# Six layers of windowed attention: norm chain in PSUM, one padded key buffer, six rotation tables, and new orders on all engines

**Profile.** How to read it: one execution, slowest core, us unless ns; L and a number is a source line. 1 busy time by engine, 2 the same in 40 slices (tenths; PEclk the granted TensorE clock), 3 DMA queues, 4 the chain that set the end, 5 groups by cost and what they waited for, 6 DMA issues and landing times. The chain is left out here.

```text
span 3731.8 us, 75598 instructions
## 1 busy us (share of the span) xinstructions
PE 3415.4 (92%) x30012; PEld 1688.8 (45%) x30012; DVE 2966.9 (80%) x3289; ACT 1832.7 (49%) x2692; POOL 2171.0 (58%) x1534
## 2 busy tenths in 40 slices
PE   5888876999999999999999999999999999999986
PEld 3222223445454545545454545545454545445443
DVE  6788847888888888888888888888888888888862
ACT  2577753454545445454545454454545454454532
POOL 2322225757666675757576666757676666667550
PEclk7899998999999999999999999999999999999998
DMA  6222132323232323333232323233332323232221
GB/s 203 72 51 59 34 99 65 72 65 73 69 78 68 81 60 71 72 80 75 63 75 68 75 69 81 63 69 75 80 76 60 77 65 77 70 79 65 65 50 46
DMA packets 178253, 270.37 MB, mean 72 GB/s; under 512 B 42480, under 2 KB 67184, under 8 KB 176240
## 3 DMA queue, kind: packets, MB, share of 16 engines
q1 hardware_dynamic: 174160, 251.10, 29.0%
q10 hardware_dynamic: 3744, 14.43, 1.1%
HBM read 44.49 MB, written 19.55 MB: 17 GB/s over the span
## 5 line engine op out<-in xcount | busy, mean ns | idle before, releaser
L1092 DVE SCALAR_TENSOR_TENSOR ly_prod<-ly_pj_ps,ly_few,ly_tables 128x1024 f32<-128x1024 f32 x768 | 955.9, 1271 | 225.3 <-ACT ly_sq L1219 220.4
L922 PE MATMUL ly_pj_ps<-ly_xs,ly_wqk 128*128 128x512 f32 x1536 | 804.0, 621 | 103.8 <-DVE ly_prod L1092 91.4
L1219 ACT ACTIVATE ly_sq<-ly_pj_ps 128x512 f32<-128x512 f32 x768 | 454.7, 600 | 883.9 <-PE ly_pj_ps L922 591.2
L1003 PE MATMUL ly_to_ps<-ly_u,ly_mvo 128*128 128x512 f32 x1536 | 725.3, 596 | 0.9 <-DVE x_all L1165 0.9
L1250 ACT COPY ly_u<-ly_pair_ps 128x1024 f32<-128x1024 f32 x384 | 373.8, 1013 | 396.2 <-PE ly_pair_ps L991 396.2
L1322 POOL TENSOR_TENSOR ly_sx<-ly_sx,ly_smax 128x1024 f32<-128x1024 f32 x192 | 365.2, 1902 | 239.7 <-DVE ly_smax L1132 239.6
L1317 POOL TENSOR_TENSOR ly_qr<-ly_prod 128x512 f32<-128x512 f32 x192 | 244.2, 1272 | 425.5 <-DVE ly_prod L1092 420.5
L922 PEld LDWEIGHTS ly_pj_ps<-ly_xs,ly_wqk 128*128 128x128 f32 x1536 | 261.5, 191 | 499.3 <-issue 271.7
L1334 POOL TENSOR_TENSOR ly_sx<-ly_sx,ly_rsum 128x1024 f32<-128x1024 f32 x192 | 363.2, 1902 | 166.8 <-DVE ly_rsum L1140 166.8
L1003 PEld LDWEIGHTS ly_to_ps<-ly_u,ly_mvo 128*128 128x128 f32 x1536 | 280.5, 190 | 310.2 <-issue 310.2
L991 PE MATMUL ly_pair_ps<-ly_pt,ly_xt 32*128 32x512 f32 x3072 | 389.0, 620 | 25.7 <-ACT ly_u L1250 12.8
(11 more groups left out here) (112 smaller groups left out, 4259.5 us busy)
## 6 DMA issues: line engine op xcount, KB each, us to landing
ly_qp<-ly_qr SPq DMA_DIRECT2D x768, 128.0 KB, 2.4
ly_kbd<-ly_kr SPq DMA_DIRECT2D x1536, 64.0 KB, 2.0
ga_parts_dram<-ga_parts SPq DMA_DIRECT2D x16, 384.0 KB, 2.3
ga_qs<-ga_parts_dram SPq DMA_DIRECT2D x96, 64.0 KB
ga_ks<-ga_parts_dram SPq DMA_DIRECT2D x96, 64.0 KB
ly_wqk<-in_wqk SPq DMA_DIRECT2D x24, 256.0 KB, 3.4
ly_mvo<-mvo_dram SPq DMA_DIRECT2D x6, 1024.0 KB, 5.3
mvo_dram<-ga_pt ACTq DMA_DIRECT2D x4, 1024.0 KB, 4.0
```

The source lines that it names most:

```text
L922: pe.matmul(pj_ps[:, j % 2, :], wqk[:, g, j % TILES, :], xs[:, n % 2, WIN:], start=True, stop=True).then_inc(proj_ready.sem, 1)
L1003: last = pe.matmul(to_ps[:], mvo[:, h, :], u[:, :, :, h, :].rearrange("p t c q -> p (t c) q"), start=(h == 0), stop=(h == LH - 1))
L1092: dve.scalar_tensor_tensor(prod[:, k], pj_ps[:, j % 2, :].unsqueeze(1).to_broadcast([P, 2, N]), gains[:, n // B, k:k + 1], tables[:, table ...
L1219: act.activation(sq[:, k, :], pj_ps[:, j % 2, :], ACT.Square).then_inc(sq_done.sem, 1)
```

**Timings so far.**

| what | value |
|---|---|
| time, median of 3 runs | 3736.9 us (3736.53 to 3740.85) |
| the profiled execution | 3733.54 us, span 3731.8 us |
| TensorE matmuls, busy | 3415.4 us (92%) |
| VectorE, busy | 2966.9 us (80%) |
| GpSimd, busy | 2171.0 us (58%) |
| ScalarE, busy | 1832.7 us (49%) |
| TensorE's granted clock, mean | 0.98 of full speed |

**Reference program.**

```python
def _layernorm(x): m, v = mean(x), var(x); return (x - m) / sqrt(v + 1e-5)

def reference(x, ...):                        # x: (8, 512, 128) f32
    xn = _layernorm(x)
    return x + global_attention(xn) + layers(xn)

def layers(x):                                # 6 layers, 16 heads of 64, window 32
    for i in range(6):
        x = attn_layer(shift_tokens(x), Wqkv[i], q_scale[i], k_scale[i], Wo[i]) + x
        x = ffn_layer(shift_tokens(x), ln_g[i], ln_b[i], W1[i], b1[i], W2[i], b2[i]) + x
    return x

def attn_layer(x, Wqkv, qs, ksc, Wo):
    q, k, v = heads(x @ Wqkv)
    q, k = l2norm(q) * qs, l2norm(k) * ksc
    q = q * cos * scale + rotate_half(q) * sin * scale
    k = k * cos / scale + rotate_half(k) * sin / scale
    # 16 windows of 32 queries, each against its own keys and those of the window before
    attn = softmax(where(mask, -max, 8 * q_window @ k_two_windows.T))
    return merge_heads(attn @ v_two_windows) @ Wo

def ffn_layer(x, g, bln, W1, b1, W2, b2):
    a, gate = split(layernorm(x) * g + bln) @ W1 + b1
    return (a * gelu(gate)) @ W2 + b2
```

**Patch.**

- The sums of squares stay in PSUM (`sq_sums`, a part of `nq_ps`) and so does the chain's scratch `rt`; the buffers `ss` and `rt` in SBUF go. In the chain, `y*y` and then `*x` become `y*x` and then `*y`. The next item's sums now wait for the end of the chain, not for its first step.
- One padded key buffer `kbd` instead of two: the copy of a group of keys waits for the scores of the group before.
- Six rotation tables instead of four, with signs in them, so that GpSimd makes both halves of a rotation with one addition of 128x1024 instead of a subtraction and an addition of 128x512.
- All five engines have new orders; an item passes through one body more (`x_5`).

Of the new orders the removed lines are cut:

```diff
...
     for i in range(3):
         eng.wait_ge(steps.sem, steps.at(batch, n + 3 * i + 1))
-        eng.scalar_tensor_tensor(t, y, 1.0, y, ALU.mult, ALU.mult).then_inc(steps.sem, 1)
+        eng.tensor_tensor(t, y, x, ALU.mult).then_inc(steps.sem, 1)
         eng.wait_ge(steps.sem, steps.at(batch, n + 3 * i + 2))
-        eng.scalar_tensor_tensor(t, t, -0.5, x, ALU.mult, ALU.mult).then_inc(steps.sem, 1)
+        eng.scalar_tensor_tensor(t, t, -0.5, y, ALU.mult, ALU.mult).then_inc(steps.sem, 1)
         eng.wait_ge(steps.sem, steps.at(batch, n + 3 * i + 3))
...
-        tables = sb("tables", [P, 4, N])
+        tables = sb("tables", [P, 6, N])
...
-        ss = sb("ss", [P, NRN])
-        rt = sb("rt", [P, NRN])
-        kbd = sb("kbd", [P, 2, 2, 2, WIN + N])
+        kbd = sb("kbd", [P, 2, 2, WIN + N])
...
+        sq_sums, rt = nq_ps[:, P:P + NRN], nq_ps[:, 272:272 + NRN]
...
-            for i in range(-1, ITEMS + 4):
-                body(i, known(i + 1), *(known(i - k) for k in range(5)))
+            for i in range(-1, ITEMS + 5):
+                body(i, known(i + 1), *(known(i - k) for k in range(6)))
...
             def keys(n, g):
-                if UNITS * n + g >= 2:
-                    sp.wait_ge(s_ready.sem, UNITS * n + g - 1)
+                if UNITS * n + g:
+                    sp.wait_ge(s_ready.sem, UNITS * n + g)
-                            sp.dma_start(kbd[dst:dst + 32, g % 2, p, z, WIN:], kr[src:src + 32, g, half]).then_inc(kbd_loaded[g % 2].sem, 16)
+                            sp.dma_start(kbd[dst:dst + 32, p, z, WIN:], kr[src:src + 32, g, half]).then_inc(kbd_loaded[g % 2].sem, 16)
...
+            def body(i, x_ahead, x_0, x_1, x_2, x_3, x_4, x_5):
+                if x_1 is not None: queries(x_1, 3)
+                if x_5 is not None: next_up(x_5)
+                if x_1 is not None: keys(x_1, 0); next_wqk(x_1, 3)
                 if x_0 is not None: queries(x_0, 0)
                 if x_1 is not None: keys(x_1, 1)
+                if x_0 is not None: queries(x_0, 1)
                 if x_1 is not None: keys(x_1, 2)
+                if x_3 is not None: next_mvo(x_3)
+                if x_0 is not None: queries(x_0, 2); next_wqk(x_0, 0)
                 if x_1 is not None: keys(x_1, 3)
+                if x_0 is not None: next_wqk(x_0, 1); next_wqk(x_0, 2)
...
             def square_sums(n, g):
-                    pe.wait_ge(steps.sem, steps.at(n - 1, 1))
+                    pe.wait_ge(steps.sem, steps.at(n - 1, STEPS))
...
             def sums_by_token(n):
                 pe.wait_ge(ns_copied.sem, ns_copied.at(n, 1))
-                    pe.wait_ge(steps.sem, steps.at(n - 1, 1))
-                pe.transpose(nq_ps[:, P:2 * P], nsum[:], ident[:]).then_inc(ss_ready.sem, 1)
+                    pe.wait_ge(steps.sem, steps.at(n - 1, STEPS))
+                pe.transpose(sq_sums[:, 0:P], nsum[:], ident[:]).then_inc(ss_ready.sem, 1)
             def variance(n):
                 pe.wait_ge(csq_done.sem, csq_done.at(n, 1))
-                pe.wait_ge(steps.sem, steps.at(n + LATE - 1, 1))
+                pe.wait_ge(steps.sem, steps.at(n + LATE - 1, STEPS))
-                    last = pe.matmul(nq_ps[:, 2 * P + t:2 * P + t + 1], csq[:, t * P:(t + 1) * P], mean, start=True, stop=True, skip_group_check=True)
+                    last = pe.matmul(sq_sums[:, P + t:P + t + 1], csq[:, t * P:(t + 1) * P], mean, start=True, stop=True, skip_group_check=True)
...
-                                             kbd[:, g % 2, p, :, WIN * w:WIN * w + SPAN], start=True, stop=True, skip_group_check=True)
+                                             kbd[:, p, :, WIN * w:WIN * w + SPAN], start=True, stop=True, skip_group_check=True)
...
+            def body(i, x_ahead, x_0, x_1, x_2, x_3, x_4, x_5):
                 if x_0 is not None: project(x_0, 0, 1)
+                if x_2 is not None: scores(x_2, 3)
+                if x_3 is not None: combine(x_3, 5)
+                if x_1 is not None: spread_norms(x_1, 0)
+                if x_3 is not None: combine(x_3, 6, 7, 8, 9)
                 if x_4 is not None: spread_rstd(x_4)
+                if x_3 is not None: combine(x_3, 10, 11)
+                if x_0 is not None: project(x_0, 2, 3)
+                if x_1 is not None: spread_norms(x_1, 1)
+                if x_3 is not None: combine(x_3, 12, 13)
                 if x_1 is not None: scores(x_1, 0)
                 if x_0 is not None: square_sums(x_0, 0)
+                if x_3 is not None: combine(x_3, 14, 15)
+                if x_0 is not None: project(x_0, 4)
+                if x_2 is not None: attend(x_2, 0)
+                if x_0 is not None: project(x_0, 5, 6)
+                if x_2 is not None: attend(x_2, 1)
+                if x_0 is not None: project(x_0, 7)
+                if x_4 is not None: up(x_4, 0)
+                if x_0 is not None: project(x_0, 8); square_sums(x_0, 1)
+                if x_2 is not None: attend(x_2, 2)
+                if x_0 is not None: project(x_0, 9)
+                if x_1 is not None: scores(x_1, 1)
+                if x_4 is not None: up(x_4, 1)
+                if x_1 is not None: spread_norms(x_1, 2)
+                if x_0 is not None: project(x_0, 10, 11)
                 if x_3 is not None: centred(x_3)
+                if x_0 is not None: square_sums(x_0, 2)
                 if x_2 is not None: attend(x_2, 3)
+                if x_0 is not None: project(x_0, 12, 13)
                 if x_4 is not None: up(x_4, 2)
+                if x_0 is not None: project(x_0, 14)
+                if x_1 is not None: scores(x_1, 2)
+                if x_0 is not None: project(x_0, 15)
+                if x_1 is not None: spread_norms(x_1, 3)
                 if x_4 is not None: down(x_4)
+                if x_0 is not None: square_sums(x_0, 3)
                 if x_1 is not None: token_transposes(x_1)
                 if x_0 is not None: sums_by_token(x_0)
                 if x_3 is not None: variance(x_3)
+                if x_2 is not None: combine(x_2, 0, 1, 2, 3, 4)
...
-                    table = 2 * (k // 2)
...
+                    table = 3 * (k // 2) + (0 if k % 2 else 1)
...
                     dve.wait_ge(ss_ready.sem, ss_ready.at(k, 1))
                     dve.wait_ge(var_ready.sem, var_ready.at(k - LATE, 1))
-                dve.scalar_tensor_tensor(ss[:, lo:hi], nq_ps[:, P + lo:P + hi], TINY, eps[:, lo:hi], ALU.max, ALU.add).then_inc(steps.sem, 1)
+                dve.scalar_tensor_tensor(sq_sums[:, lo:hi], sq_sums[:, lo:hi], TINY, eps[:, lo:hi], ALU.max, ALU.add).then_inc(steps.sem, 1)
                 dve.wait_ge(steps.sem, steps.at(k, 1))
-                rsqrt(dve, rn[:, k % 2, lo:hi], ss[:, lo:hi], rt[:, lo:hi], magic.to_broadcast([P, hi - lo]), steps, k, 1)
+                rsqrt(dve, rn[:, k % 2, lo:hi], sq_sums[:, lo:hi], rt[:, lo:hi], magic.to_broadcast([P, hi - lo]), steps, k, 1)
                 dve.wait_ge(rb_ready.sem, rb_ready.at(n, 1))
...
             def scale_keys(n, g):
...
                 dve.wait_ge(spread_ready.sem, spread_ready.at(n, g + 1))
...
+            def body(i, x_ahead, x_0, x_1, x_2, x_3, x_4, x_5):
+                if x_0 is not None: products(x_0, 5, 6, 7)
+                if x_4 is not None: gated(x_4, 0)
                 if x_1 is not None: score_maxima(x_1, 0)
+                if x_0 is not None: products(x_0, 8, 9)
+                if x_1 is not None: mask_scores(x_1, 1)
+                if x_4 is not None: gated(x_4, 1)
+                if x_1 is not None: scale_keys(x_1, 2)
+                if x_0 is not None: products(x_0, 10)
+                if x_1 is not None: score_maxima(x_1, 1)
+                if x_0 is not None: products(x_0, 11)
+                if x_1 is not None: prob_sums(x_1, 0)
+                if x_0 is not None: products(x_0, 12, 13)
+                if x_1 is not None: prob_blocks(x_1, 0)
                 if x_4 is not None: gated(x_4, 2)
+                if x_1 is not None: mask_scores(x_1, 2); scale_keys(x_1, 3); score_maxima(x_1, 2)
+                if x_0 is not None: products(x_0, 14)
                 if x_4 is not None: ffn_sum(x_4)
+                if x_1 is not None: prob_sums(x_1, 1)
+                if x_0 is not None: products(x_0, 15)
+                if x_1 is not None: prob_blocks(x_1, 1); mask_scores(x_1, 3)
+                if x_0 is not None: scale_keys(x_0, 0)
+                if x_1 is not None: score_maxima(x_1, 3)
+                if x_3 is not None: normalise(x_3)
+                if x_ahead is not None: products(x_ahead, 1)
+                if x_1 is not None: prob_sums(x_1, 2)
+                if x_ahead is not None: products(x_ahead, 2)
+                if x_0 is not None: scale_keys(x_0, 1)
+                if x_1 is not None: prob_sums(x_1, 3); prob_blocks(x_1, 2)
+                if x_0 is not None: mask_scores(x_0, 0)
+                if x_1 is not None: prob_blocks(x_1, 3)
+                if x_ahead is not None: products(x_ahead, 3)
```

(172 more changed lines are left out.)

**Forecast.** TensorE was taken as the limit, with only its idle time to win: 82 us gained over 48 items, less 7 us for the drain, so 3,737 - 75 = 3,662 us, range 3,632 to 3,722 us.

**Outcome.** The kernel now needs 3.6% less time.

The changed kernel takes 3602.66 us (median of 4 runs, 3600.17 to 3605.22), the kernel before in the same comparison 3738.69 us: a ratio of 0.9636, with a 95% interval of 0.9619 to 0.9653, or 136 us less. The forecast was 75 us less, and its range ended at 3,632 us.

The account below looks back on a forecast made before the run.

Parts of the forecast that it names:

- the gain of the 48 items: TensorE's waits at one seam of each item: about 1.7 of 2.15 us go, 48 times, 82 us in all.
- The third step: At each item's seam: TensorE's new order, with `combine` products during the norm chain, matters more than about 2 us less on VectorE.
- the reason given: In TensorE's new order, five `combine` products needing nothing from the norm chain run during it, eleven more around the first projections.
- TensorE is the limit, and its idle time is what can be won: In the layers TensorE works 966.1 of 1000 us; only its 33.9 us idle can be won, about 104 us in all.
- The order matters more, and the chain about 2 us on VectorE: At each item's seam, `combine` products fill TensorE during the norm chain; the chain's move saves VectorE only about 2 us.
- In PSUM all links take near 0.3 us: In VectorE's norm chain, two instructions of 1.24 and 1.25 us shrink; with sums and scratch in PSUM all take near 0.3 us.
- The one key buffer has some 5 us to spare: With a single key buffer, each key copy, which must follow the scores before it, has some 5 us to spare.
- Rotation and tables are off the path, and two more table loads do no harm: Rotation on GpSimd and its tables are off the path; ScalarE's two more table loads an item were listed as a risk, unsized.
- 7 us given back at the drain: At the kernel's end, the deeper pipeline takes longer to empty: 7 us subtracted from the gain.

**Why the direction was right and the size wrong.**

The main cause of the 136 us is a pair: the new orders *and* the norm chain (VectorE's eleven dependent instructions for the reciprocal square root, each a link) in PSUM. With both, and the key buffers, tables and rotation left as they were, the kernel took 3595.91 us (ratio 0.9637; the full change 0.9636). With the orders alone it took 3762.47 us, 0.7% slower than before, and with the chain alone 3706.12 us, 0.9% faster. So the chain's move is worth 31 us in the old orders and some 160 us in the new ones.

Three steps of the forecast failed. It took TensorE's idle time as all that can be won and put the gain of the 48 items at 82 us; it was 120 us. It gave back 7 us at the drain and put the first bodies at nothing; together these brought 17 us. These two terms are the miss of 61 us. The third step weighed the parts wrongly: the new orders first, the chain as an extra. The forecast was for both together, so this did not show in the number. The direction was partly luck: by the reason given, the orders alone would have been a gain, and they cost 25 us.

- *TensorE is the limit, and its idle time is what can be won:* right only as to where the time lies. Its idle time in an item fell from 2.20 to 0.21 us; the forecast was 1.7 us less, and 1.99 us is what was found. As a ceiling it failed. An item became 2.49 us shorter: 0.50 us came out of TensorE's busy time (62.07 to 61.57 us), where the forecast had nothing. The author's reading is that part of this was short waits of weight loads for a buffer, counted as busy because the trace models the ends of matmuls; no run isolates it. The two operations that fell most are the up-projection, 5.70 to 5.33 us an item, and the spreading of key norms, 2.16 to 1.75 us. In 2,000 us the wait of the up-projection's weights for ScalarE's copy fell from 53.3 to 7.9 us, which fits it.
- *The order matters more, and the chain about 2 us on VectorE:* this failed. The chain was priced in the old orders, where its move took it from 5.8 to 3.6 us. In the new orders, with its sums and scratch left in SBUF, it took 9.5 us: six links are stretched where it had been three, because more GpSimd work runs beside it (each stretched link ended 0.14 to 0.16 us after a GpSimd instruction). TensorE then stands 2.4 us in each item before the spreading of the key norms, and an item takes 64.8 us instead of 61.8. `combine` covers a chain of 3.6 us, not one of 9.5.
- *In PSUM all links take near 0.3 us:* right, and the reason is sharper than the forecast had it. In the changed kernel no link of the layers took over 0.304 us, though from 1000 to 3000 us all of them ran beside a GpSimd instruction. With only the scratch back in SBUF the two kinds of link with both inputs in SBUF went to 1.58 and 0.82 us on average and the two with one input in PSUM stayed at 0.29 to 0.30 us; the kernel took 3760.17 us, so this one buffer costs the whole gain. With the new orders alone a link with two SBUF inputs (L65) took 1.88 us beside a GpSimd instruction of 1.95 us, and 0.30 us with none beside it.
- *The one key buffer has some 5 us to spare:* that did hold in the new orders (one wait of 0.3 us in 2,000 us). With the whole change in the old orders TensorE waited 2.6 us in an item for key copies, and the kernel took 3846.4 us.
- *Rotation and tables are off the path, and two more table loads do no harm:* right; putting tables, rotation and key buffers back left the gain where it was. ScalarE's table loads rose from 2 to 4 in an item, 1.28 us each, and TensorE's idle time still fell to 0.21 us.
- *7 us given back at the drain:* from the last projection to the last down-projection 138.8 us became 142.5 us, 3.7 us more. Left out were the first bodies. From the first projection to the last the kernel needs 140.4 us less; 47 items at 2.49 us make 117 us of it, and most of the other 23 us were won while the pipeline filled. From the first projection to the sixth item's, TensorE's idle time fell from 48.4 to 30.8 us, most of it in waits for key copies (12.8 to 2.0 us). With the orders alone these were 2.5 us, with the chain alone 11.4: it is the orders that remove them. Besides, TensorE's work there fell from 235.2 to 221.6 us, as the deeper pipeline does some of it later: after the last projection it rose from 115.8 to 125.5 us.

The sum: 48 times 2.49 is 120 us where 82 were forecast, 38 us more; the filling and the drain brought about 17 us (140.4 less 3.7 less 120) where minus 7 was put down, 24 us more. The profiled executions differ by 132.3 us; the first projection began 4.5 us later in that of the changed kernel, in a part that does the same work.

**What to carry to other kernels.**

Price a part of a change in the schedule that it will run in: here one part was worth 31 us in the old order and some 160 us in the new, and the orders without it lost time. Where VectorE runs a chain of small dependent operations beside GpSimd, keep one input of each in PSUM (here such a link took 0.29 to 0.30 us beside GpSimd, and one with all inputs in SBUF 0.58 to 2.44 us), and look for the stretched links first in the timeline of both engines. Idle time of a pipelined engine is not the ceiling of a gain: here 0.50 us of 2.49 in an item came out of time that counted as busy. And price the first bodies of a pipeline apart from its steady part.

**What the runs showed of the hardware.**

With all inputs in SBUF, VectorE's chain and GpSimd took turns, one link for one GpSimd instruction: with the new orders alone, five GpSimd instructions in a row stretched five links, each to about 0.15 us after the end of the GpSimd instruction beside it. From 1000 to 3000 us of that run this holds for all 183 stretched links (0.14 to 0.16 us after). GpSimd lost little by it, its sums of 128x512 taking 1.31 to 1.33 us beside the chain and 1.26 to 1.29 us elsewhere. So in that run the length of the GpSimd instructions that run beside it, not the chain's own work of 0.30 us a link, set the chain's time of 9.47 us.

With 128x132 elements a link with an input in PSUM took 0.29 to 0.30 us, with GpSimd at work beside it or not, and one with all in SBUF 0.29 to 0.30 us when nothing ran beside it: the move itself cost nothing.

In the changed kernel GpSimd's addition of two full inputs of 128x1024 took 2.36 us, its operations of that size with a broadcast input 1.90 us. So the rotation in one step saved 0.2 us over two steps of 1.27 us in the kernel before, not a half.
